# A graph kernel on one core: three building steps per group instead of two, a wide comparison, and bf16 products issued before the fp32 ones

### Which function is being tuned?

```python
h = relu(layernorm(x))
theta = h[dst] - h[src]                          # gated layer
w = sigmoid(relu(theta @ W1 + b1) @ W2 + b2)
agg = segment_sum(w * theta, dst)
x = x + agg + indeg * (h @ W4 + b4)

h = relu(layernorm(x))                           # two graph convolutions, same edges
def conv(h, W, b):                               # s, d, w: edges with loops of weight 1
    norm = rsqrt(deg)[s] * w * rsqrt(deg)[d]
    return segment_sum((h @ W)[s] * norm, d) + b
h = relu(layer_norm(conv(h, W1, b1), gamma1, beta1))
h = layer_norm(conv(h, W2, b2), gamma2, beta2)
x = x + h
```

### Which lines change?

`BUILD` goes from (1, 1) to (1, 2): 510 of the 608 steps lie inside the gated pass, where it was 340. With the 20 steps of the tail, `TA` goes from 248 to 78, `FIRST_STORED` from 22 to 33, and the tiles multiplied directly from SBUF in the first convolution from 16 to 5. `IN_A` goes from 63 to 18 batches. The four 128-column comparisons for the source become one of 512 columns. In `apart` the twelve bf16 products of a half are issued before the wait for its gathered rows, and the four fp32 products after it, as one accumulation over the bank. GpSimd fetches the edge windows that the pass no longer leaves time for right after the last group.

```diff
-BUILD = (1, 1)
+BUILD = (1, 2)
...
-IN_A = 7 * BATCHES
+IN_A = 2 * BATCHES
...
-        early_a = [diff, sel1[:, 0:PPS * P].rearrange("p (q a) -> p q a", q=PPS)]
+        early_a = [diff[:, :, :], sel1[:, 0:PPS * P].rearrange("p (q a) -> p q a", q=PPS)]
...
                             ).then_inc(s["rows_ready"][u], 16)
+                while asked < DTB and STEPS * (2 * asked - 1) < S1 + STEPS // 2:
+                    window_of(asked)
+                    asked += 1
...
-                pe.wait_ge(s["rows_ready"][u], 16 * KU * (g // 2 + 1))
                 for j in range(KU):
                     for part in range(3):
                         pe.matmul(psE[h][:, j, :], ohT[b][:, h * KU + j, :],
-                                  pwin[b][:, part * F:(part + 1) * F], start=(part == 0), stop=False)
-                    done = pe.matmul(psE[h][:, j, :], neg[:, :], rows[u][:, j, 0:F], start=False, stop=True)
+                                  pwin[b][:, part * F:(part + 1) * F], start=(j == 0 and part == 0), stop=False)
+                pe.wait_ge(s["rows_ready"][u], 16 * KU * (g // 2 + 1))
+                for j in range(KU):
+                    done = pe.matmul(psE[h][:, j, :], neg[:, :], rows[u][:, j, 0:F], start=False, stop=(j == KU - 1))
                 done.then_inc(s["psE_ready"][h], 1)
...
+                first = (t % 2) * HALF + st * PPS
+                dve.tensor_tensor(sel_a, iota_row[:, :].unsqueeze(1).broadcast_to([P, PPS, P]),
+                                  f[:, 0, first:first + PPS].unsqueeze(2).broadcast_to([P, PPS, P]), ALU.is_equal)
                 for q in range(PPS):
-                    e = (t % 2) * HALF + st * PPS + q
-                    dve.tensor_scalar(sel_a[:, q, :], iota_row[:, :], f[:, 0, e:e + 1], None, ALU.is_equal)
+                    e = first + q
                     done = dve.tensor_scalar(sel_k[:, q, :], iota_row[:, 0:KEYS], f[:, 1, e:e + 1], f[:, 2, e:e + 1],
                                              ALU.is_equal, ALU.mult)
```

### Where does the old version spend its time?

One profiled execution on the slowest core, in us unless ns is written; L12 is line 12 of the kernel. 1 busy time (PEld: TensorE's weight loads), 2 busy tenths in 40 slices (PEclk: granted clock), 3 DMA queues, 4 the chain that ended last, 5 costly groups with the idle time before them and its releaser, 6 DMA issues.

```text
span 3696.0 us, 80299 instructions
## 1 busy us (share of the span) xinstructions
PE 3047.1 (82%) x26341; PEld 2940.3 (80%) x26341; DVE 2574.7 (70%) x13043; ACT 1199.5 (32%) x3417; POOL 2361.1 (64%) x2461
## 2 busy tenths in 40 slices
PE   3566787887788878878778887988888999999998
PEld 3466677777777777777777777888888999999998
DVE  4444578888788878878788888999998333344443
ACT  3233444454445544445444543222222000000000
POOL 1577777777777777777777772444443453577775
PEclk7788899999989999999989996999999999999999
DMA  5556666777767766777667673333333777777786
GB/s 151 158 159 163 161 161 194 200 202 204 202 190 197 194 191 192 199 201 203 192 201 197 197 193 124 115 140 109 140 106 138 287 296 287 265 297 288 289 301 219
DMA packets 416392, 730.53 MB, mean 198 GB/s; under 512 B 157969, under 2 KB 295521, under 8 KB 407895
## 3 DMA queue, kind: packets, MB, share of 16 engines
q1 hardware_dynamic: 280604, 443.33, 35.3%
q0 software_dynamic: 104128, 267.61, 26.5%
q10 hardware_dynamic: 31248, 14.48, 1.4%
HBM read 566.75 MB, written 178.24 MB: 202 GB/s over the span
## 4 chain that ended last, share of the span: by engine, by line
POOL 27%; PE 22%; DVE 21%; issue 12%; DMA 11%; ACT 4%; SPq 2%; ACTq 0%; POOLq 0%; DVEq 0%
POOL rows L842 21%; PE psA L1297 11%; POOL V L862 6%; DVE rows L1768 5%; DMA rows<-table,idx 4%; DVE rows L1767 4%; DMA A<-sums 4%; DVE psE L1644 3%; PE psE L1208 2%; PE psE L1313 2%; ACT V L998 2%; DMA V<-table,relr 2%; PE psO L1269 2%; PE psE L1206 2%; DVE oh L1634 1%
## 5 line engine op out<-in xcount | busy, mean ns | idle before, releaser
L842 POOL DMA_INDIRECT rows<-table,idx x1616 | 1559.5, 965 | 513.9 <-issue 474.5
L862 POOL DMA_INDIRECT V<-table,relr x792 | 758.8, 958 | 546.7 <-PE psE L1313 272.6
L1208 PE MATMUL psE<-rows,neg 128*128 128x128 f32 x3232 | 764.3, 320 | 0.0
L1206 PE MATMUL psE<-pwin,ohT 128*128 128x128 bf16 x4848 | 568.9, 229 | 223.5 <-DMA rows<-table,idx 207.6
L1206 PEld LDWEIGHTS psE<-pwin,ohT 128*128 128x128 bf16 x4848 | 425.3, 104 | 274.4 <-issue 231.7
L1221 PE MATMUL psA<-V,oh 128*128 128x131 f32 x3232 | 481.0, 295 | 79.8 <-ACT V L998 72.9
L1208 PEld LDWEIGHTS psE<-rows,neg 128*128 128x128 f32 x3232 | 532.4, 207 | 0.0
L998 ACT ACTIVATE V<-rows,V 128x128 f32<-128x128 f32 x1616 | 516.9, 390 | 13.1
L1221 PEld LDWEIGHTS psA<-V,oh 128*128 128x128 f32 x3232 | 435.9, 207 | 90.1 <-issue 56.0
L1644 DVE SCALAR_TENSOR_TENSOR psE<-psE,v_w 128x128 f32<-128x128 f32 x1616 | 420.3, 320 | 117.5 <-PE psE L1208 116.0
L993 ACT ACTIVATE V<-z,b2col 128x4 f32<-128x4 f32 x404 | 121.7, 301 | 1004.5 <-DVE psE L1644 994.6
(11 more groups left out here) (190 smaller groups left out, 5033.3 us busy)
## 6 DMA issues: line engine op xcount, KB each, us to landing
A<-s_d SPq DMA_DIRECT2D x30, 3136.0 KB
H<-s_d SPq DMA_DIRECT2D x30, 3136.0 KB
relr<-relr_d SPq DMA_DIRECT2D x202, 256.0 KB
s_d<-A SPq DMA_DIRECT2D x57, 768.0 KB
s_d<-H SPq DMA_DIRECT2D x57, 768.0 KB
rows<-table,idx POOLq DMA_INDIRECT x1616
pwin<-pwin_d SPq DMA_DIRECT2D x202, 96.0 KB
s_d<-A SPq DMA_DIRECT2D x19, 832.0 KB
```

Of the source, the lines that this page charges most:

```text
L842: pool.indirect_dma_start(out=rows[u][:, j, :], out_offset=None, in_=tables[0], in_offset=bass.IndirectOffsetOnAxis(ap=idx[b][:, h * KU + ...
L862: pool.indirect_dma_start(out=g_slot[u][:, j, :], out_offset=None, in_=tables[n], in_offset=bass.IndirectOffsetOnAxis(ap=e_src[tile_no % 2 ...
L1206: pe.matmul(psE[h][:, j, :], ohT[b][:, h * KU + j, :], pwin[b][:, part * F:(part + 1) * F], start=(part == 0), stop=False)
L1208: done = pe.matmul(psE[h][:, j, :], neg[:, :], rows[u][:, j, 0:F], start=False, stop=True)
```

### What were the times without the change?

| | before |
|---|---|
| runs | 3714.09 us median (3708.1 to 3719.81) |
| profiled execution | 3698.03 us, span 3696.0 us |
| TensorE busy | 3047.1 us, 82% of the span |
| VectorE busy | 2574.7 us, 70% |
| ScalarE busy | 1199.5 us, 32% |
| GpSimd busy | 2361.1 us, 64% |
| mean granted TensorE clock | 0.932 |

### What was expected?

GpSimd was taken to pace the gated pass at 10.39 us per group, VectorE and TensorE then bringing a group to 10.8. Later steps -365, given back +155, pass +70 sum to -140 us: about 3572 us, range 3500 to 3645.

### Faster or slower?

Slower: a run takes 7.3% more time than it did.

The changed kernel takes 3987.45 us (median; 3948.43 to 4003.52), against 3711.1 us for the kernel before in the same comparison: a ratio of 1.0732 (95% interval 1.0689 to 1.0776). It is slower by 276 us, where 3572 us had been forecast.

What follows compares the result with a forecast made beforehand.

Steps and rivals of the forecast that it cites:

- GpSimd paces the pass: Gated pass of the kernel before: eight gathers with their issue take 10.1 us of a group's 10.39 us, so GpSimd sets the pace.
- VectorE and TensorE end near 10.5 us per group, so a group takes 10.8: Gated pass after the change: both engines end just above 10.39 us; 170 groups x 0.4 us add 70 us.
- The allowance for the other side: Gated pass: all VectorE and TensorE waits stay, a group takes 11.7 us, pass +220 us, kernel 3725 us; slower 0.04.
- The later steps move out of the exposed stage, minus 365 us: Stage after the gated pass: 170 steps leave, 78 stay with 18 batches; about 620 us become 255 us.
- Given back behind it, plus 155 us: Last 526 us: 11 tiles no longer multiplied beside the building and 45 batches move there, at 13.8 us per tile with its batches.
- The earlier bf16 products hide the wait for rows: Gated pass, TensorE: bf16 products issued earlier hide most of 102 us of waiting for rows.

### Why was the prediction wrong?

**The main cause.** The gated pass grew by 538 us because the third building step closed a circle of waits between VectorE, ScalarE and TensorE: a group of 1024 edges took 13.67 us instead of 10.39 with every engine at most 75% busy. VectorE may be two steps ahead of TensorE (two selector buffers), TensorE two ahead of ScalarE's copies (two PSUM banks), and ScalarE does these copies behind the gate of the same half of the next group, which VectorE has to make first. With two steps per group, the gate on which a building step depends in this way came two halves of a group before it; with three it came one half before, and for every third step in the same half. One more selector buffer, and nothing else, took the changed kernel from 3987.45 to 3601.86 us: VectorE's waiting for TensorE at the building steps fell from 575 to 1.6 us. ScalarE's copies moved ahead of the gate, and nothing else, took it to 3689.39 us, and both together to 3577.41 us. With the third step put into the kernel before alone, with its narrow comparisons and its old order of products, the kernel took 4012.56 us. Whether a third PSUM bank would open the circle as well was not run.

The Trainium skill, on its page "TensorE: Matmul & The Clock Gate" (Architectural detail: the array is 16× 32×32, not 1× 128×128), calls the queues of ScalarE and VectorE strict FIFO. The trace of the changed kernel agrees for ScalarE: the products that two of its copies read were done at 1502.64 and 1506.48 us, ScalarE stood idle for 3.41 us up to 1508.01, and yet the copies start at 1509.53 and 1509.90 us, as the weighing that stands ahead of them ends. Moving the copies ahead in the program took 298 us off.

**GpSimd paces the pass.** Right for the kernel before (10.1 of 10.39 us per group), and right again with the copies first and three buffers (21.6 us of waiting for ScalarE in 1500). In the changed kernel it did not hold: GpSimd waited 348 us for buffers.

**VectorE and TensorE end near 10.5 us per group, so a group takes 10.8.** This step failed. It summed each engine's busy time (9.5 us on VectorE, 9.4 on TensorE) and the waits it had before, and took the rest as free. The busy times were near: with the circle open they measured 9.6 and 9.1 us. (Even the step's own numbers give 10.8 us for VectorE, 9.5 and 1.3 of waiting, and 10.3 for TensorE, not 10.5 for both.) What was missing is a place for a wait that the change creates, and the code shows it: how many steps each engine may be ahead, and what stands ahead of the releasing instruction in its queue. The allowance for the other side, 11.7 us per group, added up old waits and so was too low as well. The term was 70 us and measured 538.

With the circle open the pass was 147 us longer than before (three buffers) or 128 us (both changes), so some excess over 70 us remains. The sum left out a second thing, that the gathers get longer. All gathers of the pass (count, busy us, mean ns), before and with both changes:

```profile
L842 POOL DMA_INDIRECT rows<-table,idx x1616 | 1559.5, 965 | 513.9 <-issue 474.5 <-ACT V L998 39.4
```

```profile
L844 POOL DMA_INDIRECT rows<-table,idx x1616 | 1682.4, 1041 | 515.8 <-issue 488.1 <-ACT V L1003 27.6
```

They take 123 us more, nearly all of the 128. With the wide comparison alone, at two steps per group, the pass was 39 us longer.

**The later steps move out of the exposed stage, minus 365 us.** Measured 399: from the last gather to the first tile loaded back it took 241 us, not 640. The direction and size held, but its terms were off: a step was priced as the sum of mean durations, 2.5 us before and 2.0 to 2.1 after. From start to start in the timeline it is 1.75 us in the kernel before and 1.57 us with the wide comparison alone, as an operation starts before the one ahead of it has ended:

```profile
2505.05 0.27 DVE L1767 TENSOR_SCALAR rows<-iota_row,tst 128x128 f32<-128x128 f32 x1
...
2506.80 0.27 DVE L1767 TENSOR_SCALAR rows<-iota_row,tst 128x128 f32<-128x128 f32 x1
```

```profile
2501.15 0.68 DVE L1766 TENSOR_TENSOR rows<-iota_row,tst 128x512 f32<-128x512 f32 x1
...
2501.75 1.05 DVE L1770 TENSOR_SCALAR rows<-iota_row,tst 128x98 f32<-128x98 f32 x4
...
2502.72 0.15 DVE L1664 TENSOR_TENSOR pair_deg<-degs 128x1 f32<-128x1 f32 x1
```

The wide comparison saves 0.18 us a step, not 0.4 to 0.5; with it alone the 268 steps of that stage took 42 us less. That the stage came out near its forecast is in part luck: by these starts its 98 steps are 154 us and not 196, while the rest of it, put at 57 us, took 87.

**Given back behind it, plus 155 us.** Measured 166, with 11 more tiles and 45 more batches. The price, 13.8 us for a tile with its share of the batches, covers 29 of those 45, and the sum still came within 11 us.

**The earlier bf16 products hide the wait for rows.** Not seen. With two steps per group and the wide comparison, TensorE waits 171.5 us for rows with the new order and 177.9 us with the old one, and the medians are 3698.16 and 3696.62 us. GpSimd paced the pass in both: it waited 14.8 and 25.4 us for ScalarE in 1500.

**The total.** 3572 us was forecast and 3987.45 measured. With the circle open (copies first and three buffers), the kernel of the same diff took 3577.41 us. That is not a confirmation of the sum: it has another order on ScalarE and one more buffer, and that it lands near is luck, as its pass misses the forecast by 58 us one way (128, not 70) and its later steps by 41 us the other (406 us less, not 365).

### What carries over to other kernels?

Before adding a step to a loop that several in-order engines share, count for every buffer how many steps its writer may be ahead, find the instruction that frees it, and see what stands ahead of that in its queue. Busy shares of 80% with slack everywhere do not say that a step fits: here a third step cost 538 us of pass with no engine over 75% busy, and one 3.6 KB buffer per partition gave 386 us of the kernel back. When all engines grow idle at once after more work was added, look in the waits for a circle, and cut it where a buffer can be added.

### What was not expected of the hardware?

A 512-column comparison of two SBUF operands on VectorE lengthens GpSimd's gathers that start while it runs. Added alone, with two steps per group, it raised the mean gather from 968 to 1002 ns; with three steps per group, in the kernel with the copies first and three buffers, it was 1059 ns. In the kernel with the wide comparison alone, timeline:

```profile
1509.65 0.95 POOL L842 DMA_INDIRECT rows<-table,idx  x1 [0.30 <-issue]
...
1510.59 0.68 DVE L1766 TENSOR_TENSOR diff<-iota_row,tst 128x512 f32<-128x512 f32 x1
...
1510.90 1.19 POOL L842 DMA_INDIRECT rows<-table,idx  x1 [0.30 <-issue]
```

The gather that starts under the comparison takes 1.19 us, the one ahead of it 0.95 us. Which of the two starts first makes the difference. Of the 1135 gathers between 700 and 2200 us in that kernel, the 135 that start while a wide comparison runs take 1.21 us in the mean, the 198 during which a comparison starts take 0.95 us, and the others 0.98 us. So the median hardly moves (946 ns before, 949 ns), while the longest gather goes from 1272 to 1464 ns.

The Trainium skill says on its page "GPSIMD Engine Reference" (Key points) that GpSimd shares its SBUF interfaces with VectorE and contends with VectorE instructions that have two SBUF inputs. The wide comparison has two such inputs (`iota_row` and `tst`) and the narrow one a column of scalars, and the runs agree: 1002 against 964 to 968 ns.

TensorE's granted clock between 700 and 2200 us was 0.87 in the changed kernel, 0.93 before, 0.91 with three buffers and 0.94 with both changes: it was lowest in the kernel in which TensorE idled in the circle. TensorE's busy time per group was 10.1 us there and 9.1 us with both changes, of 13.67 and 11.18 us. How much of that 1 us lies on the circle was not measured; the whole of it would be less than a third of the 3.28 us by which the group grew.
